# Summing messages into nodes: half-size units with a tile each, two load queues, places computed on GpSimd

## The edit

The sums also run in units of 256 edges with a node tile each, two units a group: 110 groups of four 128-row blocks in place of 122. Each group takes two loads, one on SyncE's queue and one on ScalarE's. GpSimd computes `low`. TensorE still does four matmuls a group, into two PSUM regions, and VectorE adds these one after the other to two node tiles, each with a register read of its own. The plan makes the windows of 256 for both orders; `penn` becomes bf16.

```diff
...
-            for k, (to, at, rows) in enumerate(((0, 0, NG), (1, 0, P), (1, P, NU - P))):
+            for k, (to, at, rows) in enumerate(((0, 0, P), (0, P, NU - P), (1, 0, P), (1, P, NU - P))):
...
+    def load_sums(queue, g, u):
+        at = queue.value_load(home[0:1, g * GU + u:g * GU + u + 1], min_val=0, max_val=E)
+        if g >= RS:
+            queue.wait_ge(s_sum, g - RS + 1)
+        elif g == 0:
+            landed(queue)
+        queue.dma_start(rw[g % RS][:, u * UQ:(u + 1) * UQ, :].rearrange("p q r -> p (q r)"),
+                        mtab[bass.ds(at, UE), :].rearrange("(p q) r -> p (q r)", p=P)).then_inc(s_rows[g % RS], 16)
...
             def homes(g):
-                dve.wait_ge(s_rows[g % RS], 16 * (g // RS + 1))
-                link(V.tensor_scalar(low[:, g % 2], rw[g % RS][:, :, C], nhome[:, g:g + 1], None, ALU.add))
+                dve.wait_ge(s_low, g + 1)
                 if g >= 2:
                     dve.wait_ge(s_sum, g - 1)
-                V.tensor_tensor(hott[g % 2][:], bc(cst["iota"][:], 1, G), bc(low[:, g % 2], 2, P),
+                V.tensor_tensor(hott[g % 2][:], bc(cst["iota"][:], 1, G), bc(low[:, g % BG], 2, P),
                                 ALU.is_equal).then_inc(s_here, 1)
 
             def take(g):
-                b = dve.value_load(hgb[0:1, g:g + 1], min_val=0, max_val=NT - 1)
-                to = agg[:, bass.ds(b, 1), :].rearrange("p a c -> p (a c)")
-                dve.wait_ge(s_sum, g + 1)
-                V.tensor_tensor(to, to, p_m[g % 2][:, 0, :], ALU.add).then_inc(s_took, 1)
-                dve.wait_ge(s_took, g + 1)
+                for u in range(GU):
+                    b = dve.value_load(hgb[0:1, g * GU + u:g * GU + u + 1], min_val=0, max_val=NT - 1)
+                    to = agg[:, bass.ds(b, 1), :].rearrange("p a c -> p (a c)")
+                    dve.wait_ge(s_sum, g + 1)
+                    V.tensor_tensor(to, to, p_m[g % 2][:, u, :], ALU.add).then_inc(s_took, 1)
+                    dve.wait_ge(s_took, g * GU + u + 1)
...
                 for q in range(G):
-                    last = T.matmul(p_m[g % 2][:, 0, :], hott[g % 2][:, q, :], rw[g % RS][:, q, 0:C],
-                                    start=(q == 0), stop=(q == G - 1))
+                    last = T.matmul(p_m[g % 2][:, q // UQ, :], hott[g % 2][:, q, :], rw[g % RS][:, q, 0:C],
+                                    start=(q % UQ == 0), stop=(q % UQ == UQ - 1))
                 last.then_inc(s_sum, 1)
...
+            for g in range(NUG):
+                load_sums(act, g, 1)
...
             landed(pool)
+            for g in range(NUG):
+                pool.wait_ge(s_rows[g % RS], 16 * GU * (g // RS + 1))
+                if g >= BG:
+                    pool.wait_ge(s_here, g - BG + 1)
+                nc.gpsimd.tensor_tensor(low[:, g % BG].rearrange("p (u q) -> p u q", u=GU),
+                                        rw[g % RS][:, :, C].rearrange("p (u q) -> p u q", u=GU),
+                                        bc(nhome[:, g * GU:(g + 1) * GU], 2, UQ), ALU.add).then_inc(s_low, 1)
...
```

More of the change, by code:

```diff
@@ L22 @@
 GE = G * P
-NG = (E + NT * (GE - 1)) // GE
 UE, GU, UQ = 2 * P, 2, G // 2
@@ L187, in plan_edges @@
     w["cmp"], w["at"], w["start"] = a.sb("cmp", [P, K]), a.sb("at", [P, 1]), a.sb("start", [P, 1])
-    wide = [a.sb(f"wide{k}", [P, 2, P]) for k in range(3)]
+    wide = [a.sb(f"wide{k}", [P, 2, P]) for k in range(4)]
     later = a.sb("later", [P, 1])
@@ L301, in _ @@
             link(V.tensor_scalar(later[:], cst["ip"][:], float(P), None, ALU.add))
[L302 to L312, removed]
+            for k in range(2):
+                if k:
+                    dve.wait_ge(s_sums, 2)
+                window_ends(link, V, total_ps[k], w, UE)
+                for m, window in enumerate((cst["ip"], later)):
+                    window_columns(link, V, cst, w, UE, window[:, 0:1], wide[2 * k + m]).then_inc(s_wide, 1)
+                    dve.wait_ge(s_wide, 2 * k + m + 1)
+            dve.wait_ge(s_row, 2)
+            window_rows(link, V, row_ps[0], buckets[0], starts[0], gbs[0][0:1, :], NU, 2 * P)
+            dve.wait_ge(s_row, 4)
             window_rows(link, V, row_ps[1], buckets[1], starts[1], gbs[1][0:1, :], NU, 2 * P)
@@ L506, in message_rows @@
          "line", "seg", "back", "isend", "cnt", "penn", "clear", "lines"))
-    s_shift, s_n, s_agg, s_here, s_sum, s_took, s_bias, s_blank = (
-        a.sem(m) for m in ("shift", "n", "agg", "here", "sum", "took", "bias", "blank"))
+    s_shift, s_n, s_agg, s_here, s_sum, s_took, s_bias, s_blank, s_low = (
+        a.sem(m) for m in ("shift", "n", "agg", "here", "sum", "took", "bias", "blank", "low"))
     s_rows = [a.sem(f"rows{s}") for s in range(RS)]
@@ L550, in store_seg @@
                 sp.dma_start(segtab[t, 0:w], seg[t % 2][0:w]).then_inc(s_segst[t % 2], 16)
[L552 to L559, removed]
             for g in range(9):
@@ L573, in _ @@
             store_seg(NB - 1)
-            for g in range(NG):
-                load_sums(g)
-            sp.wait_ge(s_sum, NG)
+            for g in range(NUG):
+                load_sums(sp, g, 0)
+            sp.wait_ge(s_sum, NUG)
             for e in range(late, E0):
@@ L703, in _ @@
             homes(0)
-            for g in range(NG):
-                if g + 1 < NG:
+            for g in range(NUG):
+                if g + 1 < NUG:
                     homes(g + 1)
@@ L764, in sums @@
             def sums(g):
-                pe.wait_ge(s_rows[g % RS], 16 * (g // RS + 1))
+                pe.wait_ge(s_rows[g % RS], 16 * GU * (g // RS + 1))
                 pe.wait_ge(s_here, g + 1)
                 if g >= 2:
-                    pe.wait_ge(s_took, g - 1)
+                    pe.wait_ge(s_took, GU * (g - 1))
                 else:
@@ L2414, in build @@
             constants(nc, Pool_(nc, c1, "const"), cst)
-        gb = [top.sb(f"gb{k}", [33, of], I32) for k, of in enumerate((NG, NU))]
-        ix1, penn = top.sb("ix1", [P, NUG, G], I32), top.sb("penn", [P, NUG * G])
+        gb = [top.sb(f"gb{k}", [33, of], I32) for k, of in enumerate((NU, NU))]
+        ix1, penn = top.sb("ix1", [P, NUG, G], I32), top.sb("penn", [P, NUG * G], BF16)
         ewz = top.sb("ewz", [P, G, C], BF16)
@@ L2428, in build @@
             starts = [places[32:33, :] for places in gb]
-            buckets = [b.sb(f"bucket{k}", [P, of]) for k, of in enumerate((NG, NU))]
+            buckets = [b.sb(f"bucket{k}", [P, of]) for k, of in enumerate((NU, NU))]
             dump = b.sb("dump", [P, 3 * BG, G])
```

## What the kernel has to compute

```python
gathered = edge_val[:, None] * x[edge_col]                              # 50000 messages of 256 columns
e1 = jax.ops.segment_sum(gathered, edge_row, num_segments=N_NODES)      # here
e4 = x - e1 * (learnable_diag + 1.0)
out = e4 @ weight + bias
```

## Baseline

| what | us |
| --- | --- |
| three runs, median | 2816.41 (2809.51 to 2816.46) |
| the profiled execution's own time | 2807.01 |
| its span in the trace | 2805.2 |
| TensorE busy in the span (share) | 1883.9 (67%) |
| VectorE busy | 1659.0 (59%) |
| stage of the sums, first to last matmul of line 772 | 808.7 to 1037.3 |
| in 950 to 1000 us: TensorE, VectorE busy | 49.90, 36.72 |
| in 950 to 1000 us: granted clock, DMA share, GB/s | 1.00, 0.87, 293 |

### One profiled run, no edit

The page is one execution under the profiler, slowest core; times in us unless marked ns, Lnnn a source line. Parts: engine busy times, 40 slices in busy tenths (PEclk is TensorE's granted clock), DMA queues, the critical chain, the costliest instruction groups (busy, mean ns, idle before and its releaser), DMA issues. The chain is left out here.

```text
span 2805.2 us, 41265 instructions
## 1 busy us (share of the span) xinstructions
PE 1883.9 (67%) x11427; PEld 1411.0 (50%) x11427; DVE 1659.0 (59%) x3404; ACT 783.1 (28%) x1987; POOL 1095.9 (39%) x1108
## 2 busy tenths in 40 slices
PE   3444444544469986599937267666667678599698
PEld 1333333433347765499925145445545456344387
DVE  8544444444457768665566067777777788753444
ACT  7222222222200002133327033333333333333121
POOL 0466566666620000255500635545555554000143
PEclk9677777777779998699968579989988988799799
DMA  3344443334378861522251424433434443422253
GB/s 97 106 146 152 147 142 135 136 134 138 134 257 282 291 226 48 174 72 71 70 163 40 130 78 120 112 107 111 118 113 119 118 123 103 167 90 92 94 176 114
DMA packets 203757, 368.02 MB, mean 131 GB/s; under 512 B 63193, under 2 KB 111162, under 8 KB 203159
## 3 DMA queue, kind: packets, MB, share of 16 engines
q1 hardware_dynamic: 148066, 205.99, 22.3%
q0 software_dynamic: 54624, 159.35, 18.2%
q10 hardware_dynamic: 850, 0.04, 0.0%
HBM read 235.32 MB, written 130.87 MB: 131 GB/s over the span
## 5 line engine op out<-in xcount | busy, mean ns | idle before, releaser
L2120 POOL DMA_INDIRECT att_rows<-hdram,top_ix x440 | 443.0, 1007 | 505.3 <-DVE att_msg L2363 251.8
L874 POOL DMA_INDIRECT mtab<-first_w,msgs_ix x280 | 281.1, 1004 | 172.5 <-issue 83.3
L2150 PE MATMUL att_p_h<-heads_parts,att_hz 128*128 x1320 | 206.3, 318 | 108.3 <-issue 65.1
L2201 PE MATMUL att_p_acc<-att_msg,att_hot 128*128 128x264 f32 x880 | 246.1, 427 | 13.6 <-DVE att_total L2377 6.0
L2235 ACT ACTIVATE att_enc<-att_p_z 128x1024 f32<-128x1024 f32 x110 | 112.7, 1024 | 497.0 <-DMA exp_rows<-ntab,ffn0x_gat 388.5
L2307 DVE TENSOR_TENSOR att_enc<-att_enc,att_p_h 128x1024 f32<-128x1024 f32 x110 | 134.0, 1218 | 190.8 <-remote 114.6
L2150 PEld LDWEIGHTS att_p_h<-heads_parts,att_hz 128*128 128x128 bf16 x1320 | 144.1, 111 | 180.1 <-issue 137.7
L736 PE MATMUL msgs_p_m<-nodes_n,msgs_hott 128*128 x592 | 186.2, 469 | 65.0 <-issue 49.7
L1176 POOL IOTA route_column<- 128x50 f32 (+1 forms) x2 | 0.3, 170 | 584.5 <-ACTq L1172 584.5
L637 DVE TENSOR_TENSOR first_w<-msgs_p_m,msgs_sorted 128x1024 f32<-128x1024 f32 x70 | 85.7, 1224 | 216.6 <-PE msgs_p_m L736 82.3
L2201 PEld LDWEIGHTS att_p_acc<-att_msg,att_hot 128*128 128x128 f32 x880 | 177.9, 213 | 56.3 <-issue 24.0
(11 more groups left out here) (407 smaller groups left out, 3995.7 us busy)
## 6 DMA issues: line engine op xcount, KB each, us to landing
first_w<-mtab SPq DMA_DIRECT2D x77, 520.0 KB
etab<-msgs_et SPq DMA_DIRECT2D x110, 288.0 KB
att_hz<-etab SPq DMA_DIRECT2D x110, 288.0 KB
msgs_rw<-mtab SPq DMA_DIRECT2D x45, 520.0 KB
htab<-hid_hr SPq DMA_DIRECT2D x12, 1024.0 KB, 4.2
first_w<-in_L_ffn_w SPq DMA_DIRECT2D x16, 512.0 KB
ffn0x_w<-in_L_ffn_w SPq DMA_DIRECT2D x16, 512.0 KB
ffn_w<-in_L_ffn_Wd SPq DMA_DIRECT2D x8, 1024.0 KB
```

What stands on the lines that cost most here:

```text
L874: nc.gpsimd.indirect_dma_start(mtab, bass.IndirectOffsetOnAxis(ap=ix[:, g, q:q + 1], axis=0), rw[g % RS][:, q, :], None).then_inc(s_free[g ...
L2120: nc.gpsimd.indirect_dma_start(rows[:, g % RS, q, :], None, hdram, bass.IndirectOffsetOnAxis(ap=ix1[:, g, q:q + 1], axis=0)).then_inc(s_ro ...
L2150: last = T.matmul(p_h[:, q, :], hott_of(g, q), own[g][q // UQ][:, k, H:HN], start=(k == 0), stop=(k == 2))
L2201: last = T.matmul(p_acc[u % 2][:, 0:HW], hot[g % 2][:, q, :], msg[g % 2][:, q, :], start=(r == 0), stop=(r == UQ - 1))
```

## Timing with the edit

Change in run time: +1.8%.

The changed kernel took 2872.98 us (median of ten runs, 2862.71 to 2887.93) against 2818.80 us for the kernel before (ten runs, 2809.51 to 2839.60): a ratio of 1.018, with a 95% interval of 1.0148 to 1.0212. It is slower by 54 us in the medians. The profiled execution has a span of 2858.8 us, 53.6 us more than before.

A forecast was written before the change was run, and what follows sets the result against it. The two-group loop with VectorE was the bound: 3.64 - 0.26 + 0.42 + 0.55 + 0.05 = 4.40 us, so 110 groups take 242 us, 20 more, plus 1 for the plan. Forecast 2837 us, 8 times in 10 between 2814 and 2850.

The forecast's parts named there:

- its sign: Whole kernel: slower than the kernel before by over 0.3%, chance 0.73; within 0.3% 0.14, faster by over 0.3% 0.13.
- The loop with VectorE sets the pace, not TensorE's work: Stage of the sums, kernel before: two-group loop 3.64 us, 1.82 a group; TensorE's own work for two groups 3.32 us.
- The second read stands bare, the first one stays hidden: VectorE's loop: second read starts only once the first addition is done, about 0.55 us; first read stays behind `hott`.
- A read on VectorE costs 0.55 us, as on SyncE: VectorE's register read: estimated as long as on SyncE and TensorE, about 0.55 us, plus 0.05 for the hand-over.
- The period is half of the two-group loop, 2.20 us, and VectorE's own row of work is as long: Stage of the sums: loop 4.40 us for two groups, 2.20 a group; VectorE's row as long, with almost no idle time.
- its forecast of 20 more: Stage of the sums: 110 groups make 242 us against 222 for 122 groups before, 20 us more.
- The plan's extra columns: Plan: a fourth set of window columns adds an estimated 1 us.
- The loads and GpSimd cost nothing: Stage of the sums: loads aren't the limit, either queue needs 1.09 us a group; GpSimd works ahead.
- The way to the other side: VectorE's read at about 0.1 us: loop 3.95 us, 110 groups 217 us, about 2810 us; faster by over 0.3%: chance 0.13.

## Afterwards

### Why the direction was right and the size was not

The main cause of the 54 us is one register read per group on VectorE. Each group of the changed kernel adds two results to two node tiles, and the number of the second tile is read into a register only behind the wait for the first addition. VectorE stands still there for 0.77 us in each of 110 groups. With that read left out (both results then go to the first tile), and all else of the change kept, the stage of the sums, from its first load to its last addition, fell from 280.7 to 225.0 us and the whole kernel to 1.000 times the time of before. With only the single read of the kernel before moved behind the wait for the addition, and nothing else changed, that stage rose from 233.8 to 272.5 us and the kernel took 1.0167 times the time of before. The prediction had this mechanism, and its sign, right. What it had wrong is the size of the read, 0.60 us where the runs show 0.77; of the 36 us by which the kernel came out above the forecast of 2837 us, 26.9 lie in this stage.

**The loop with VectorE sets the pace, not TensorE's work: right.** The loop goes from a group's weight load over its addition and the one-hot blocks (`hott`) of the group two further on to that group's weight load. In the kernel before, with `low` computed on GpSimd and the loads in halves on two queues, the period fell from 1.82 to 1.72 us a group, with TensorE then loading weights without a break.

**The second read stands bare, the first one stays hidden: right.** The first addition follows the end of `hott` by 0.06 us (923.74 + 0.69 to 924.49), with its read inside `hott`'s time; the second addition waits 0.77 us.

**A read on VectorE costs 0.55 us, as on SyncE: this is the step that failed, the term was too small.** The prediction took 0.60 us with the hand-over. The instructions alone are nearly that long: VectorE's sequencer, which works through the engine's instruction stream, shows them in the trace of the kernel after (line 668 the read, line 671 the address of the addition; duration ns min/median/max, first and last start):

```profile
L668 DVEq TENSOR_LOAD <-top_gb x220: 297/302/316, 816.9 to 1090.2; - x110
L668 DVEq FUSED_REGOPS  x220: 183/183/190, 817.2 to 1090.6; - x110
L668 DVEq SEQ_ASSERT  x220: 23/23/29, 817.5 to 1090.8; - x110
```

```profile
L671 DVEq FUSED_REGOPS  x220: 64/64/71, 820.0 to 1090.8; - x110
```

They sum to 0.302 + 0.183 + 0.023 + 0.064 = 0.57 us. But the engine's hole is 0.77 us. Another 0.20 us pass in the steps around these instructions: in the group at 924.49 us about 0.04 us from the end of the first addition to the start of the read, 0.12 between the four instructions, and 0.05 from the address to the second addition. The Trainium skill's page Perfetto Trace Analysis, section Per-engine timelines, says that the recorded time of a sequencer's own instruction leaves out its wait for semaphores and the time in which an update spreads. The trace fits that, with 0.57 us recorded in a hole of 0.77 us, though the wait for the addition can be no more than the 0.04 us ahead of the read.

The price came from the pace of SyncE's issues, and TensorE's idle time of 1.15 us before a product with two reads seemed to confirm it. That agreement was luck. In the trace of the kernel before, the first of the two reads starts at 502.39 us, 0.35 us before TensorE's idle time begins, so the idle time holds less than two reads. From that start to the product at 503.89 it is 1.50 us, 0.75 a read, close to what VectorE then showed.

**The period is half of the two-group loop, 2.20 us, and VectorE's own row of work is as long: this held at the predicted read and not at the real one.** With the read as measured, the two-group loop is the 3.64 us of before, less 0.26 for `low`, plus 0.42 for the second addition and 0.77 for the read: 4.57 us, 2.29 a group. VectorE's own row, addition, read, addition and `hott` with the short steps between, is longer: 0.42 + 0.77 + 0.42 + 0.04 + 0.69 + 0.07 = 2.41 us, and this is what the trace shows. With 0.60 us for the read the row would be 2.24 us, 0.04 above the loop; but the row holds a read whole and the loop shares it over two groups, so the longer read made the row the limit. The period came out 0.21 us a group above the forecast, 0.17 from the size of the read and 0.04 from taking the loop for the limit. Times 110 that is 23 us of the 26.9 us by which the stage missed its forecast of 20 more. The loop's sum gives the runs in which it is the longer one: with the read moved ahead of the wait, which left a hole of 0.41 us, 3.64 - 0.26 + 0.42 + 0.41 = 4.21 us, 2.10 a group as measured; without the read and with the two additions together 0.04 us longer, 3.84 us, 1.92 a group against 1.91.

**Small terms.** The plan's extra columns cost 2.5 us in the two traces, not the estimated 1. The first addition comes 9.4 us behind the first load and not 8.2, and the last group ends with another read and addition, 1.2 us; neither was in the sum. About 1.5 us of the stage stay unaccounted for.

**The loads and GpSimd cost nothing: right.** With half-size loads on two queues and `low` on GpSimd, and nothing else, in the kernel before, the ratio was 0.9978 (0.9947 to 1.0009). Loads of 2080 bytes a partition moved 310 GB/s at 1.72 us a group, loads of 4160 bytes in the kernel before 293 GB/s at 1.82 us: each rate is what the pace asked for. The Trainium skill's page DMA: Bandwidth & Descriptors, section Specifications, puts the least transfer for full rate at 512 bytes. Both sizes here lie above that, and the run agrees in that halving cost no rate; no run here goes below it.

**The way to the other side, a kernel faster by 5 us or more if the read took about 0.1 us, fails at 0.77 us.** Even with the read left out altogether the kernel was not clearly faster in total (1.000, 0.9969 to 1.0031): with the second addition the period is 1.91 us, and twelve groups fewer at that pace make the stage 8.8 us shorter than before, of which the plan takes 2.5 back. What is left of it, 6 us, is 0.2% of the kernel, inside that interval.

### What to carry to other kernels

Before a loop body on an engine gets a second copy of an operation whose address comes from a register, look where the read will stand. Behind a wait for the engine's own last operation it was bare here (0.77 us); behind the issue of `hott`, 0.69 us long, it was hidden (0.06 us between `hott` and the addition). Put the read ahead of the wait: moving this one by a single line took the stage from 280.7 to 247.6 us. Both reads behind the issue of `hott` were not run. When a change loads one engine in a loop of several, add up both the loop's latency and that engine's own row of work, its reads included, and take the longer. VectorE was busy only 32.05 of 50 us while its row was full, since busy time leaves its reads out.

### What the runs showed that was not expected

A read of one number into a register held VectorE for 0.77 us where it was bare, nearly twice the 0.42 us of adding 128 x 256 numbers. And it can run beside an operation already issued: with the read ahead of the wait for the first addition, the hole was 0.41 us, so 0.36 of the addition's 0.42 us covered it.
